# Graph network layer: the iota operand of both one-hots read from PSUM

### What is the reference?

```python
def _mlp(h, W, b, gamma, beta):
    h = jax.nn.relu(h @ W + b)
    mu = jnp.mean(h, axis=0)
    var = jnp.mean(jnp.square(h - mu), axis=0)
    return gamma * (h - mu) * jax.lax.rsqrt(var + EPS) + beta

node_feat = _mlp(x, W_node, b_node, g_node, beta_node)
edge_feat = _mlp(edge_attr, W_edge, b_edge, g_edge, beta_edge)
row, col = (edge_index[0], edge_index[1])          # src, dst (sorted)
message = jnp.concatenate([x[row], x[col], edge_feat], axis=1)
message = _mlp(message, W_msg, b_msg, g_msg, beta_msg)
agg = jax.ops.segment_sum(message, col, num_segments=N)
x = _layernorm(x + agg + node_feat)
```

### Which lines change?

Four copies ahead of the loop put both iotas into elements 256 to 296 of PSUM banks 6 and 7, as float32. `oh` of buffer b reads the row of window numbers from bank 6 + b. `oht` was a `tensor_scalar` with the partition number as its scalar; it becomes a `tensor_tensor` whose second source is the partition number in bank 7 - b, broadcast along the 1024 edges. The outputs and the first sources stay as they were.

```diff
+IW = 256
...
+            for b in range(2):
+                step(dve.tensor_copy(ps[:, 6 + b, IW:IW + W], iota_w[:, :]))
+                step(dve.tensor_copy(ps[:, 6 + b, IW + W:IW + W + 1], iota_p[:, :]))
+
             def oht(s, b, n):
                 dve.wait_ge(dl_in[b], n * 16)
-                dve.tensor_scalar(OHT[:, b, :], dlB[:, b, :], iota_p[0:KB, :], None, ALU.is_equal)\
+                dve.tensor_tensor(OHT[:, b, :], dlB[:, b, :],
+                                  ps[0:KB, 7 - b, IW + W:IW + W + 1].to_broadcast([KB, SE]), ALU.is_equal)\
                     .then_inc(oht_done, 1)
 
             def oh(sup, b):
-                dve.tensor_tensor(HXb[:, b, :, C1:HX], iota_w[:, :].unsqueeze(1).to_broadcast([P, TS, W]),
+                dve.tensor_tensor(HXb[:, b, :, C1:HX], ps[:, 6 + b, IW:IW + W].unsqueeze(1).to_broadcast([P, TS, W]),
                                   dloc[:, bass.ds(sup * TS, TS)].unsqueeze(2).to_broadcast([P, TS, W]), ALU.is_equal)\
                     .then_inc(oh_done, 1)
```

### What did one profiled run look like?

One profiled execution on the slowest core, in us unless ns is written; L12 is line 12 of the kernel. 1 busy time (PEld: TensorE's weight loads), 2 busy tenths in 40 slices (PEclk: granted clock), 3 DMA queues, 4 the chain that ended last, 5 costly groups with the idle time before them and its releaser, 6 DMA issues.

```text
span 4273.1 us, 60961 instructions
## 1 busy us (share of the span) xinstructions
PE 3066.1 (72%) x18852; PEld 2610.2 (61%) x18852; DVE 1489.2 (35%) x3303; ACT 1240.1 (29%) x1876; POOL 3166.4 (74%) x3284
## 2 busy tenths in 40 slices
PE   6678888077776777767777677777777677766767
PEld 5452222077776666666676676767667666666666
DVE  3569999022222222222222222222222222222224
ACT  1439998022222222212222221222222122221224
POOL 7777777777777777777777777777777777777774
PEclk9999999998887878878778878777888787788885
DMA  7755555343433333333333333433343333333331
GB/s 216 257 175 144 141 143 140 80 100 82 99 93 84 93 84 91 87 91 93 85 91 86 93 86 91 94 86 91 84 93 90 87 92 88 91 86 92 92 85 60
DMA packets 281604, 441.71 MB, mean 103 GB/s; under 512 B 124194, under 2 KB 133724, under 8 KB 277108
## 3 DMA queue, kind: packets, MB, share of 16 engines
q1 hardware_dynamic: 172285, 249.01, 19.4%
q0 software_dynamic: 103168, 158.67, 19.1%
q10 hardware_dynamic: 5932, 31.64, 3.1%
HBM read 379.72 MB, written 59.30 MB: 103 GB/s over the span
## 4 chain that ended last, share of the span: by engine, by line
POOL 71%; issue 25%; PE 1%; SPq 1%; DMA 1%; DVE 0%; ACT 0%; POOLq 0%; DVEq 0%; ACTq 0%
POOL G L511 71%; PE ps L733 1%; SPq L337 1%; DMA tabA<-Hpre 0%; PE ps L891 0%; POOL G L560 0%; DMA G<-tabA,idx_all 0%; POOLq L529 0%; DVE bst L1208 0%; DVE mv L1199 0%; PE ps L824 0%; ACT G L684 0%; ACT HXb L689 0%; DVE sd L1194 0%; SPq L333 0%
## 5 line engine op out<-in xcount | busy, mean ns | idle before, releaser
L511 POOL DMA_INDIRECT G<-tabA,idx_all x3160 | 3069.4, 971 | 1033.0 <-issue 1032.7
L824 PE MATMUL ps<-HXb 128*97 128x137 f32 x6448 | 1185.2, 356 | 902.9 <-DVE gacc L1075 873.1
L824 PEld LDWEIGHTS ps<-HXb 128*97 128x97 f32 x6448 | 1085.9, 220 | 942.8 <-DVE gacc L1075 909.9
L813 PEld LDWEIGHTS ps<-w3p,rO 97*128 97x128 f32 x6448 | 1067.5, 202 | 81.1 <-issue 36.8
L813 PE MATMUL ps<-w3p,rO 97*128 97x96 f32 x6448 | 1067.6, 299 | 6.0 <-DVE rO L1049 6.0
L637 ACT ACTIVATE HXb<-Hpre 128x768 f32<-128x768 f32 x403 | 342.1, 849 | 2385.8 <-issue 1676.2
L1061 DVE TENSOR_TENSOR Hpre<-ps,G 128x768 f32<-128x768 f32 x323 | 309.3, 958 | 2063.3 <-DMA G<-tabA,idx_all 1975.0
L816 PE MATMUL ps<-Bw,rO 120*128 120x96 bf16 x3224 | 682.4, 212 | 0.0
L630 ACT ACTIVATE rO<-ps 96x1024 f32<-96x1024 f32 x404 | 405.8, 1004 | 326.5 <-PE ps L797 326.2
L1032 DVE SCALAR_TENSOR_TENSOR rO<-ps,rO 96x1024 f32<-96x1024 f32 x403 | 461.7, 1215 | 0.6 <-ACT rO L622 0.5
L786 PE MATMUL ps<-room,weS 39*96 39x512 bf16 x806 | 402.1, 641 | 72.0 <-DMA room<-pieces 61.0
(11 more groups left out here) (128 smaller groups left out, 1016.5 us busy)
## 6 DMA issues: line engine op xcount, KB each, us to landing
dlB<-dloc_rows SPq DMA_DIRECT2D x404, 240.0 KB
G<-tabA,idx_all POOLq DMA_INDIRECT x3160
spill<-G SPq DMA_DIRECT2D x80, 384.0 KB, 4.8
Gs<-spill SPq DMA_DIRECT2D x80, 384.0 KB
room<-pieces ACTq DMA_DIRECT2D x101, 288.0 KB
eaS<-pieces SPq DMA_DIRECT2D x404, 72.0 KB
pieces<-X SPq DMA_DIRECT2D x24, 404.0 KB, 3.2
Bw<-tabB SPq DMA_DIRECT2D x403, 22.5 KB
```

The source lines that it names most:

```text
L511: pool.indirect_dma_start(G[:, s % RS, t * C:(t + 1) * C], None, table, bass.IndirectOffsetOnAxis(ap=idx_all[:, s * TS + t:s * TS + t + 1] ...
L813: pe.matmul(o, rE[:, b, t * P:(t + 1) * P], w3p[:, :], start=True, stop=False)
L824: last = pe.matmul(ps[0:C1, 6 + b, 0:HX], HXb[:, b, t, 0:C1], HXb[:, b, t, :], start=(t == 0), stop=(t == TS - 1))
```

### What were the times without the change?

| | |
|---|---|
| measured, 3 runs | 4275.84 us (4270.28 to 4278.74) |
| profiled execution | 4274.95 us, span 4273.1 us |
| busy: TensorE / VectorE / ScalarE / GpSimd | 72% / 35% / 29% / 74% |
| chain of waits: GpSimd's gathers / issue | 71% / 25% |
| gathers issued between 900 and 4170 us | 2,526, median 944 ns, longest 1427 ns |
| `oht`, 120 x 1024, 404 times | 196.0 us, 485 ns each |
| `oh`, 128 x 320, 404 times | 198.0 us, 490 ns each |
| `hpre` from the ring, 323 times | 309.3 us, 958 ns each; idle before 2063.3, of it 1975.0 for the gather's DMA |

### Faster or slower?

Change in run time: -1.5%.

With the change the kernel takes 4210.7 us (median of 4 runs, 4208.93 to 4213.85); before it takes 4275.66 us (4 runs, 4270.28 to 4278.74). The ratio is 0.985, with a 95% interval of 0.9833 to 0.9867. The forecast was 4216 us, in a range of 4200 to 4245.

A forecast was written before the change was run, and what follows sets the result against it. The prediction took the issue of gathers on GpSimd as the bound, 96% of the span. 0.025 us x 2,526 gathers gives 62 us, perhaps a few left over, so about 60 us less: 4275.8 to 4216 us, range 4200 to 4245.

The forecast's parts named there:

- The sum: In the main loop, 0.025 us for each of 2,526 gathers, 62 us off the path; about 60 us less forecast.
- a few left over: Allowance in the loop's 62 us gain for a few us perhaps not coming off, giving about 60 us.
- The added work off the path: Transposed one-hot slows to about 1.2 us, giving VectorE 290 us more, hidden in waits for gathers except about 1 us.
- The allowance of about 1 us at the end: The part of VectorE's added work expected on the path, at the end and in the four copies: about 1 us.
- The gaps of 0.30 us between gathers: Issue time on GpSimd before each gather, about 0.30 us, forecast to stay.
- How long a gather is held: A gather beginning under a 0.48 us one-hot seems held until it is nearly over, taking 1.15 or 1.14 us.
- Why the one-hots held gathers: Both VectorE one-hots read only SBUF; with a PSUM source they should behave like the addition, whose gather takes 0.94 us.
- The other side: VectorE operations with a PSUM source hold gathers after all, longer per catch: about 4,400 us; chance of slower 0.04.

### Why was the prediction right?

**The main cause.** The kernel is bound by GpSimd, which issues one gather after another, and in the kernel before the two one-hots of VectorE held back gathers that ran beside them. The gathers' total busy time was 3069.4 us and is 3005.0 with the change, 64.4 of the 66.0 us by which the span fell; in the loop the longest went from 1427 to 961 ns with the median at 944 in both. What frees them is the form of the two one-hots: neither is any more an operation with two tensor sources in SBUF, or a plain tensor_scalar in SBUF. The decisive pair differs in the place of one operand alone: with the transposed one-hot at the same 1.2 us, its second operand in SBUF gives a ratio to before of 1.0343, in PSUM 0.9833.

**The sum, right.** The prediction took the stretch in one millisecond of the loop, 0.025 us a gather, times 2,526 gathers: 62 us (63 with the rounded factor), and forecast about 60. Measured were 65.0 in the medians and 64.4 in the gathers' busy time. In the trace of before, 262 gathers after 900 us took over 0.965 us, and what they had over 0.947 us sums to 63.2 us. The prediction allowed for a few left over; there were none.

**The added work off the path, right.** VectorE's transposed one-hot was estimated at 1.2 us and took 1.215, and the work added at 290 us (404 x 0.7 is 283) and came to 293.7. It filled time in which VectorE had waited: its wait for the gathers' DMA fell by 294.2 us. The allowance of about 1 us at the end wasn't needed: the stretch after the last gather took 82.8 us before and 82.9 after. The gaps of 0.30 us between gathers stayed, as forecast.

**How long a gather is held, right in outline.** The prediction read from three pairs of rows that a gather that begins under a one-hot is held until it is nearly over. In the trace of before, such a gather, of 0.94 us by itself, mostly ends 0.82 us after the one-hot does, under either of them. So only its first 0.12 us or so go ahead, and one that starts in the last 0.12 us of the one-hot is not held. A tensor_scalar also catches gathers in a second way, told at the end, which the prediction didn't have.

**Why the one-hots held gathers, too loose.** The prediction put it down to their reading only SBUF, and called the PSUM operand the remedy. That step doesn't hold as a rule: with the transposed one-hot as a tensor_scalar wholly in SBUF, but in the form that also sums its results (1272 ns), and the 128 x 320 one-hot's operand in PSUM, the kernel took 4217.12 us, a ratio of 0.9838, with no gather stretched. What the runs show is that two forms hold gathers, two tensor sources in SBUF and the plain tensor_scalar, and two do not, one source in PSUM and the tensor_scalar with a sum. A second path to SBUF that GpSimd needs as well would explain all of them; no trace shows the path itself. The Trainium skill (SBUF — State Buffer, Who interferes with whom) states this rule: VectorE shares its second read port and second write port to SBUF with GpSimd, an operation with two SBUF inputs reads through the shared one, one in a two-port mode takes both, and tensor_scalar can enter such a mode unless it writes out its accumulator. The runs agree with this rule for all five versions of the transposed one-hot tried: the two that it leaves out stretched no gather, and the other three did, the plain tensor_scalar, the one walked in steps of 128 elements (544 us of stretch) and two sources in SBUF (199 us). That the stepped one runs in a two-port mode is not shown: it took 2523 ns.

**Which one-hot mattered.** The prediction didn't weigh them. With the 128 x 320 one-hot's iota in PSUM alone the ratio was 0.9899, about 44 us; with the transposed one's alone it was 0.9942, about 27 us, both on a chip on which before took 4289.44 us. The first comes right after the addition that waits for a gather's data, and 178 of the 211 gathers that started under it between 900 and 4100 us of the trace of before were stretched (over 0.965 us), for 46.3 us together; 60 of the 106 under the transposed one were, for 12.1 us. So its start isn't random to the gathers'. The timed gain of the transposed one is larger than these 12 us. Against the changed kernel's 0.9833 the transposed one's run lies 47 us higher and the other 28, and their traces have 46.8 and 28.2 us of stretch left between 900 and 4000 us. So what isn't accounted for seems to lie in the kernel before on that chip, of which there is no trace; it stays open.

**The other side.** The prediction gave about 4,400 us, 124 above before, if the one-hots went on holding gathers at their slower rate. The transposed one was run so: with both its sources in SBUF, at 1.2 us, the kernel took 4434.98 us, 146 us above before (4289.44 on that chip).

### What carries over to other kernels?

Where GpSimd issues indirect DMAs back to back and sets the time, compare the longest of them with the median and look in the timeline at what VectorE runs when a long one starts: here operations with two SBUF sources, and plain tensor_scalar operations in SBUF, cost gather time though VectorE was 35% busy. Moving one operand of each to PSUM (0.985 here), or giving the tensor_scalar a sum as well with the other one's operand in PSUM (0.9838), freed the gathers; the price, here 294 us of VectorE's time, is nothing as long as VectorE waits for the gathers anyway. A slower operation that still holds gathers makes it worse: a ratio of 1.0343 with two SBUF sources at 1.2 us, 1.1412 with a stepped tensor_scalar at 2.5 us.

### What did the runs show of the hardware?

- A gather can be caught at two points. An operation with two SBUF sources catches only one that has just started or starts under it: in the run with both operands of the 1.22 us one-hot in SBUF, a gather that had begun 0.38 us earlier took 0.95 us, and of the 265 between 900 and 4100 us that had begun 0.15 us or more earlier none took over 0.957. A plain tensor_scalar also catches one already on its way: one that had begun 0.52 us before a tensor_scalar of 2.50 us, walked in steps of 128 elements, took 3.15 us and ended 0.13 us after it; with the contiguous tensor_scalar of 0.48 us one took 1.11 us and ended 0.12 us after it. This fits a read at the start and a write later on, if, as by the rule of the shared ports above, only the tensor_scalar uses the second write port too; that reading is inferred.
- A gather that starts under the stepped tensor_scalar ends about 0.31 us after it (2529.22 + 2.72 against 2529.12 + 2.50 gives 0.32), and not 0.82 as under two SBUF sources or under the contiguous tensor_scalar. Why it gets further wasn't tried.
- The tensor_scalar with bf16 elements 256 bytes apart in both source and output takes 2523 ns for 120 x 1024 elements, about twice the 1212 to 1219 ns of the tensor_tensor forms.
- The blocking goes both ways: in the trace of before, the transposed one-hot, a contiguous tensor_scalar, is usually 0.48 us but took 0.56 at 2555.09, where it began while a gather was running. With only the 128 x 320 one-hot's operand moved to PSUM, the 77 that began about 0.6 us into a gather took 0.58 us in the median, those that began with none running 0.48. The line of the gather and that of the one-hot, in the trace of before:

```profile
2554.47 0.94 POOL L511 DMA_INDIRECT G<-tabA,idx_all  x1 [0.30 <-issue]
...
2555.09 0.56 DVE L1049 TENSOR_SCALAR rO<-dlB,iota_p 120x1024 bf16<-120x1024 bf16 x1
```
